# A two-layer graph kernel: node blocks of 512 rows in natural order, and the first layer's own rows turned by VectorE instead of TensorE

### What does this kernel compute?

```python
h = relu(layernorm(x))
out = h @ W_self + b_self
for r in range(3):
    agg = segment_sum(h[src] * (edge_type == r), dst)
    out = out + relu((h + agg) @ W1[r] + b1[r]) @ W2[r] + b2[r]
x = x + out                                       # first layer
h = relu(layernorm(x))
src, dst = src + loops, dst + loops               # one loop to each node
deg = segment_sum(1, dst)
norm = deg[src] ** -0.5 * deg[dst] ** -0.5
agg = segment_sum((h @ W_gcn)[src] * norm, dst) + b_gcn
x = x + agg @ W_dense + b_dense                   # second layer
```

### What was edited?

The blocks have 512 nodes, four tiles of 128, and row j*128+p of a block lies on partition p, tile j. There are still 20 blocks, and the last has 272 nodes in three tiles (128, 128, 16), so that there are 79 tiles in place of 80; TensorE works on 272 columns and three tiles there, ScalarE and VectorE still on full width in the first layer. A DMA of a block is one issue in pieces of one row, where it was two issues, of partitions 0 to 111 and 112 to 124, with four rows in a run. For blocks 1 to 19 of the first layer TensorE's `transpose` and ScalarE's copy of it to `ht` are gone: VectorE turns `h` into `ht` by 16 instructions of 32 partitions by 512 elements, put in three groups (7, 4, 5) between its hidden steps, and the layernorm of those rows stands some steps earlier. The first block is still turned by TensorE. The body of the last block but one is written out, since its successor is short.

```diff
-    P, J = 125, 4
+    P, J = 128, 4
     BN = P * J
-    NB = N // BN
+    NB = -(-N // BN)
+    LAST = N - (NB - 1) * BN
+    TAIL = [min(P, LAST - j) for j in range(0, LAST, P)]
...
-    x_blocks = x.rearrange("(b p j) d -> b p j d", p=P, j=J)
-    out_blocks = out.rearrange("(b p j) d -> b p j d", p=P, j=J)
+    assert KC * 128 == D and EJ * EP == E and BN == 2 ** 9 and 1 < len(TAIL) < J
+
+    def in_blocks(a):
+        return a[0:(NB - 1) * BN, :].rearrange("(b j p) d -> b p j d", p=P, j=J)
+
+    x_blocks, out_blocks = in_blocks(x), in_blocks(out)
...
                     def load(to, b, signal):
-                        for p0, p1 in PARTS:
-                            sp.dma_start(to[p0:p1, :, 0:D], x_blocks[b, p0:p1, :, :]).then_inc(signal, 16)
+                        sp.dma_start(to[:, :, 0:D], x_blocks[b]).then_inc(signal, 16)
+
+                    def load_tail(to, source, width, signal, n):
+                        for j in range(1, len(TAIL)):
+                            sp.dma_start(to[0:TAIL[j], j, 0:width], tail_rows(source, j)).then_inc(tail_in, 16)
+                        sp.wait_ge(tail_in, 16 * (len(TAIL) - 1) * n)
+                        sp.dma_start(to[0:TAIL[0], 0, 0:width], tail_rows(source, 0)).then_inc(signal, 16)
...
-                    def transposed(b, half, free, banks=(sum_bank[0], sum_bank[1]) * 2):
+                    def transposed_first(half):
                         for c in (2 * half, 2 * half + 1):
-                            act.wait_ge(t_done, 2 * b + half + 1)
-                            act.wait_ge(agg_added, KC * R * b)
-                            act.activation(ht[:, c, :], banks[c][:, 0:BN], ACT.Copy).then_inc(t_copied, 1)
-                        if free:
-                            act.wait_ge(*free)
+                            act.wait_ge(t_done, half + 1)
+                            act.activation(ht[:, c, :], u_bank[c][:, 0:BN], ACT.Copy).then_inc(t_copied, 1)
                         for c in (2 * half, 2 * half + 1):
-                            act.wait_ge(t_copied, KC * b + 2 * half + 2)
+                            act.wait_ge(t_copied, 2 * half + 2)
+                            act.activation(g_hi[1][:, c, :], ht[:, c, :], ACT.Copy).then_inc(self_high, 1)
...
+                    def transposed(b, half):
+                        act.wait_ge(t_done, 2 * (b + 1))
+                        act.wait_ge(z_done, STEPS * (b - 1) + 2 * KC)
+                        for c in (2 * half, 2 * half + 1):
                             act.activation(g_hi[1][:, c, :], ht[:, c, :], ACT.Copy).then_inc(self_high, 1)
...
-                    def own(b):
-                        dve.wait_ge(x_in, 32 * (b + 1))
-                        nodes.on_vector(dve, b, h)
+                    SQUARES = tuple((a, q) for a in range(P // 32) for q in range(128 // 32))
+
+                    def own_stats(b):
+                        dve.wait_ge(x_in, 16 * (b + 1))
+                        for j in range(J):
+                            taken = nodes.stats_on_vector(dve, j, h)
+                        return taken
+
+                    def own_scale(b, taken):
+                        nodes.scale_on_vector(dve, b, h, nodes.variance_on_vector(dve, b, h, taken))
+
+                    def turn(b, squares):
+                        dve.wait_ge(nodes.ready, J * (b + 1))
+                        for a, q in squares:
+                            step = dve.transpose(
+                                ht[32 * q:32 * q + 32, :, :].rearrange("p c (j a i) -> p j c a i", j=J, i=32)[:, :, :, a, :],
+                                h[32 * a:32 * a + 32, :, :].rearrange("p j (c q i) -> p j c q i", c=KC, i=32)[:, :, :, q, :])
+                        return step
...
+                            taken = own_stats(b + 1)
                         hidden(b, 4)
                         if head:
                             dve.wait_ge(z_done, KC)
                             one_hot(hot_q, iota_q, NB * J, qidx)
+                        if more_blocks:
+                            own_scale(b + 1, taken)
...
-                            own(b + 1)
+                            turn(b + 1, SQUARES[0:7])
                         hidden(b, 7)
                         if head:
                             one_hot(hot_p, iota_p, P, prt).then_inc(hots_ready, 1)
                         if more_blocks:
                             stats(R * (b + 1))
+                            turn(b + 1, SQUARES[7:11])
...
+                            turn(b + 1, SQUARES[11:]).then_inc(t_done, 2)
+                        hidden(b, 9, not more_blocks)
+                        if more_blocks:
                             transposed(b + 1, 0)
-                        hidden(b, 9, not more_blocks)
+                        hidden(b, 10, not more_blocks)
                         if more_blocks:
                             transposed(b + 1, 1)
-                        hidden(b, 10, not more_blocks)
-                        if more_blocks:
                             summed(R * (b + 1), 0, 0)
...
-                    def transpose(b, half):
-
-                        pe.wait_ge(nodes.ready, J * (b + 1))
-                        if half:
-                            pe.wait_ge(t_copied, KC * b + 2)
-                        else:
-                            pe.wait_ge(g_ready, KC * R * b)
-                        for c in (2 * half, 2 * half + 1):
-                            for j in range(J):
-                                mm = pe.transpose(sum_bank[c % 2][:, j * P:(j + 1) * P],
-                                                  h[:, j, c * 128:(c + 1) * 128], ident[0:P, 0:P])
-                        mm.then_inc(t_done, 1)
...
-                            mm = split_product(pe, hid_bank[s % 2][:, 0:BN],
+                            mm = split_product(pe, hid_bank[s % 2][:, 0:cols],
                                                (w1_hi[:, at, m * 128:(m + 1) * 128], w1_lo[:, at, m * 128:(m + 1) * 128]),
-                                               (g_hi[r][:, k, :], g_lo[r][:, k, :]), k == 0, k == KC - 1)
+                                               (g_hi[r][:, k, 0:cols], g_lo[r][:, k, 0:cols]), k == 0, k == KC - 1)
...
+                    def body(b, head=False, cols=BN, tiles=J):
                         w = R * b
                         early(b, head)
                         first(b, 8, head)
                         if head:
                             degrees()
                         second(b, 7)
+                        first(b, 9)
+                        second(b, 8, head)
+                        first(b, 10)
+                        second(b, 9)
                         if head:
                             pe.wait_ge(deg_ready, 1)
-                        transpose(b + 1, 0)
-                        first(b, 9)
-                        second(b, 8, head)
-                        transpose(b + 1, 1)
-                        first(b, 10)
-                        second(b, 9)
-                        aggregate(w + 3, 0, (t_copied, KC * (b + 2)))
+                        aggregate(w + 3, 0, (g_ready, KC * (w + 3)))
                         first(b, 11)
                         second(b, 10)
                         aggregate(w + 3, 1, (g_ready, KC * (w + 3) + 2))
                         more.on_tensor(pe, rounds, w + 3, sum_bank)
                         second(b, 11)
-                        first(b + 1, 0)
-                        own(b + 1)
+                        first(b + 1, 0, cols=cols)
+                        own(b + 1, range(tiles))
...
-                        early(b)
-                        first(b, STEPS - KC)
-                        second(b, STEPS - KC - 1)
+                        early(b, False, LAST, len(TAIL))
+                        first(b, STEPS - KC, cols=LAST)
+                        second(b, STEPS - KC - 1, tiles=len(TAIL))
                         for s in range(STEPS - KC + 1, STEPS):
-                            first(b, s)
+                            first(b, s, cols=LAST)
...
-                    with pe.Fori(1, NB - 1) as b:
+                    with pe.Fori(1, NB - 2) as b:
                         body(b)
+                    body(NB - 2, False, LAST, len(TAIL))
                     last(NB - 1)
```

More of the change, by code:

```diff
@@ L340, in build_program @@
         nodes = Nodes("nodes0", layer0, 0)
-        prt, qidx, rank = (sb(n, [P, EJ], F32, layer0) for n in ("prt", "qidx", "rank"))
-        iota_p, iota_q = (sb(n, [P, k], F32, layer0) for n, k in (("iota_p", P), ("iota_q", NB * J)))
-        deg, root, y2 = (sb(n, [P, NB * J], F32, layer0) for n in ("deg", "root", "y2"))
+        prt, qidx, rank = (sb(n, [EP, EJ], F32, layer0) for n in ("prt", "qidx", "rank"))
+        with ExitStack() as at:
+            iota_p, iota_q = (sb(n, [EP, k], F32, at) for n, k in (("iota_p", P), ("iota_q", NB * J)))
+        root, y2, deg = (sb(n, [P, NB * J], F32, layer0) for n in ("root", "y2", "deg"))
```

(76 more changed lines are left out.)

174 lines of the change are left out of this document (87 added, 87 removed).

### What does the profiler show before the change?

One profiled execution on the slowest core, in us unless ns is written; L12 is line 12 of the kernel. 1 busy time (PEld: TensorE's weight loads), 2 busy tenths in 40 slices (PEclk: granted clock), 3 DMA queues, 4 the chain that ended last, 5 costly groups with the idle time before them and its releaser, 6 DMA issues.

```text
span 2026.9 us, 27756 instructions
## 1 busy us (share of the span) xinstructions
PE 2000.3 (99%) x8960; PEld 1617.5 (80%) x8960; DVE 1194.4 (59%) x2472; ACT 880.5 (43%) x1485; POOL 357.7 (18%) x386
## 2 busy tenths in 40 slices
PE   7999999999999999999999999999999998999999
PEld 5778888888888888888888888888888886888887
DVE  6755555555555555556555555555455635778885
ACT  4534344353443434434434344344343435565563
POOL 1101101101011010110110101101101013755552
PEclk9999999999999999999999999999999998999999
DMA  5310202202012022020220211202202024456563
GB/s 173 111 52 24 67 3 67 67 6 67 25 50 65 6 69 64 10 67 16 55 69 7 68 41 32 64 6 67 69 8 68 24 76 114 130 175 172 154 174 115
DMA packets 47136, 136.57 MB, mean 67 GB/s; under 512 B 8742, under 2 KB 8758, under 8 KB 39447
## 3 DMA queue, kind: packets, MB, share of 16 engines
q1 hardware_dynamic: 37436, 115.35, 20.2%
q0 software_dynamic: 9600, 20.59, 3.8%
q10 hardware_dynamic: 42, 0.02, 0.0%
HBM read 104.76 MB, written 42.17 MB: 72 GB/s over the span
## 4 chain that ended last, share of the span: by engine, by line
PE 95%; DVE 2%; ACT 1%; DMA 1%; issue 0%; SPq 0%; POOL 0%; POOLq 0%; DVEq 0%; ACTq 0%
PE out_bank L266 18%; PE out_bank L267 18%; PE out_bank L268 18%; PE hid_bank L266 11%; PE hid_bank L268 11%; PE hid_bank L267 10%; PE sum_bank L1127 3%; PE sum_bank L1118 2%; PE sum_bank L1261 1%; PE hid_bank L1261 1%; PE sum_bank L1254 1%; PE hid_bank L1254 1%; PE out_bank L1290 1%; DMA h<-in_x 0%; DVE w_lo L374 0%
## 5 line engine op out<-in xcount | busy, mean ns | idle before, releaser
L266 PE MATMUL hid_bank<-g_hi,w_hi 128*128 128x500 f32 x960 | 377.7, 393 | 0.0
L268 PE MATMUL hid_bank<-g_hi,w_lo 128*128 128x500 f32 x960 | 374.7, 390 | 0.0
L266 PE MATMUL out_bank<-w_hi,hid_hi 128*125 128x512 f32 x944 | 374.4, 397 | 0.1
L267 PE MATMUL out_bank<-w_lo,hid_hi 128*125 128x512 f32 x944 | 374.0, 396 | 0.0
L267 PE MATMUL hid_bank<-g_lo,w_hi 128*128 128x500 f32 x960 | 373.6, 389 | 0.0
L268 PE MATMUL out_bank<-w_hi,hid_lo 128*125 128x512 f32 x944 | 371.8, 394 | 0.0
L860 DVE TENSOR_TENSOR hid_lo<-hid_bank,hid_hi 128x500 fp32r<-128x500 f32 x236 | 160.2, 679 | 347.4 <-ACT hid_hi L690 347.4
L680 ACT ACTIVATE g_hi<-sum_bank 128x500 fp32r<-128x500 f32 x240 | 140.6, 590 | 314.6 <-DVE sum_bank L849 314.6
L686 ACT ACTIVATE hid_bank<-hid_bank,b_col 128x500 f32<-128x500 f32 x240 | 155.7, 649 | 241.4 <-PE hid_bank L268 241.4
L266 PE MATMUL out_bank<-ws_hi,g_hi 128*125 128x512 f32 x640 | 253.9, 397 | 3.2 <-DVE g_lo L962 2.6
L268 PE MATMUL out_bank<-ws_hi,g_lo 128*125 128x512 f32 x640 | 253.5, 396 | 0.0
(11 more groups left out here) (196 smaller groups left out, 2428.0 us busy)
## 6 DMA issues: line engine op xcount, KB each, us to landing
res<-mid SPq DMA_DIRECT2D x20, 903.0 KB
h<-in_x SPq DMA_DIRECT2D x20, 896.0 KB
res<-in_x SPq DMA_DIRECT2D x20, 896.0 KB
mid<-res SPq DMA_DIRECT2D x19, 903.0 KB
out<-res SPq DMA_DIRECT2D x19, 896.0 KB
w_whole<-in_L_gnn_W SPq DMA_DIRECT2D x6, 1024.0 KB, 14.4
res<-mid SPq DMA_DIRECT2D x20, 104.8 KB
h<-in_x SPq DMA_DIRECT2D x20, 104.0 KB
```

Of the source, the lines that this page charges most:

```text
L266: pe.matmul(bank, s_hi, m_hi, start=start, stop=False)
L267: pe.matmul(bank, s_hi, m_lo, start=False, stop=False)
L268: return pe.matmul(bank, s_lo, m_hi, start=False, stop=stop)
```

### How fast was the old version?

| what | value |
|---|---|
| time, median of 3 runs (lowest to highest) | 2026.35 us (2022.73 to 2027.74) |
| the profiled execution's own time, and its span | 2028.44 us, 2026.9 us |
| TensorE matmuls busy | 2000.3 us, 99% of the span, 8960 of them |
| TensorE weight loads busy (beside the matmuls) | 1617.5 us, 80% |
| VectorE busy | 1194.4 us, 59% |
| ScalarE busy | 880.5 us, 43% |
| GpSimd busy | 357.7 us, 18% |
| TensorE's share of the chain that ended last | 95% |
| DMA | 136.57 MB in 47136 packets |

### Did it help?

The kernel now needs 2.4% less time.

| | time, median (lowest to highest) | ratio to before, 95% interval |
|---|---|---|
| before | 2027.05 us (2022.73 to 2029.25) | |
| after | 1978.4 us (1976.7 to 1980.3) | 0.9763 (0.9744 to 0.9782) |

A forecast was written before the change was run, and what follows sets the result against it. TensorE was taken to bound the first layer. Turns 33, missing tile 14 and short matmuls 11 us less, against 14 and 2 us added, gave 42 us less: 1985 us, range 1974 to 2012 us.

The forecast's parts named there:

- the blocks at 9 us net: New blocks: 14 us less by the missing tile, 11 less in the last block, against 14 and 2 us added.
- The turns of the own rows: First layer, TensorE: removing 304 turns in 38 sets of eight, 0.86 us a set, saves 33 us.
- small waits at most: VectorE's turns between hidden steps: waits expected to be small, some 2 us in all.
- VectorE can take 16 turns to a block: First layer: 0.68 us each, 11 us a block, VectorE 67% busy; seven turns, 4.8 us, fit between steps 5.5 us apart.
- the way to the other side: Turns of some 1.4 us delay hidden steps some 3 us in two of three places; some 2085 us, slower at 0.09.
- A missing tile: One tile fewer removes 60 matmuls of 0.23 us, 12 of them in the second layer: 14 us less.
- the last block's short matmuls: Last block: 144 matmuls of `first` fall from 500 to 272 columns, distance 0.15 us by estimate: 11 us less.
- the weight load of 0.19 us, taken as a bound: Last block's short matmuls: a weight load alone is 0.19 us, one of two bounds around the 0.15 us distance.
- Twelve more columns: 12 more columns add 5 ns on 144 matmuls of `first` in each of 19 blocks: 14 us more.
- the gathering: Gathering matmuls, also with added columns: 2 us more.
- The second layer and the DMA: Smaller 2 KB DMA pieces matter in the second layer alone, where loads are issued blocks ahead: counted as nothing.

### Why was the prediction right, and which terms were off?

The time was forecast as 1985 us in a range of 1974 to 2012, 42 us less than before, and was 1978.4 us, 48.6 us less. The main cause is TensorE's own time: its matmuls were busy for 99% of the span before, and the change took 57 us of them away (2000.3 to 1943.1 us) while the rest of the span grew by only 7 us (26.6 to 33.8 us). With the turns alone put back on TensorE the kernel took 2003.6 us, so moving them is worth 25 us and the new blocks 24 us. But the sum came out better than its terms. The turns were forecast at 33 us and the blocks at 9 us net: one part was 8 us too high and the other 15 us too low, and that the total was off by only 6.6 us is in part luck.

- *The turns of the own rows cost TensorE 0.86 us for each of 38 sets, 33 us.* The price was right: 17 middle blocks were 30.6 us shorter than with the turns on TensorE, 0.90 us a set. The step that failed is "small waits at most, some 2 us in all". In the first block, where VectorE also splits the weights and builds the edge tables, the earlier layernorm and the turns made the stage 6.9 us longer than with the turns on TensorE. 2.8 us of it went when GpSimd's addition of the bias was held back behind one of these splits; the rest stayed with VectorE's load.
- *VectorE can take 16 turns to a block.* Right in the middle blocks: a turn took 0.70 us against the 0.68 us assumed, VectorE was busy for 70% of an 80 us stretch against the 67% forecast, and TensorE's busy time in that stretch was 79.97 us. The argument named the right quantity, the time between two steps, but the room was thin: the hidden part behind each group was ready 1.4, 0.6 and 1.1 us before its use. With each turn done twice the kernel took 2195.5 us; the way to the other side that the prediction gave, 2085 us, counted two places of a block where three waited, 7.3 us a block together, and it left out the clock, which was granted at 0.96 over the span.
- *A missing tile is 60 matmuls of 0.23 us, 14 us, and the last block's short matmuls give 11 us.* With the turns on TensorE in both kernels, the last block and the products of it that stand in the block ahead made the first layer 23.2 us shorter, where the forecast had 22 us in this layer (48 of the 60 matmuls, 11 us, and the short ones, 11 us). The distance of the 272-column matmuls was 0.15 us by estimate and is 0.13 us in the trace, which alone makes some 14 us for the short matmuls in place of 11; the weight load of 0.19 us, taken as a bound, is none, since it overlaps the one before it.
- *Twelve more columns cost 5 ns on every matmul of `first`, 14 us, and 2 us for the gathering.* The price was right: the distance between matmuls of `first` went from 0.228 to 0.233 us in the middle blocks. But another term was missing. With the turns on TensorE in both, the 17 middle blocks took 8.4 us more than before, not the 13 us that 0.78 us a block (144 matmuls of `first` and 12 of gathering, 5 ns each) makes. The missing term is on the side of the matmuls with 512 moving columns. The own products (`h` with W_self) started 6 ns sooner after one another (0.2324 to 0.2267 us), which is 4.4 us in these blocks, and those with W2 1 ns sooner (0.2330 to 0.2320 us), 2.0 us. With 125 of the 128 stationary columns used, and nothing else changed on TensorE, the kernel took 1987.2 us, 8.8 us more; the own products were back at 0.232 us, while those with W2 stayed at 0.2320 us, so that their 1 ns has another cause.
- *The second layer and the DMA count nothing beyond the missing tile.* The fusion and the second layer were 9.4 us shorter, and 7.6 us in the variant with the turns on TensorE, whose second layer is the same; the terms of the forecast had 2 us. 3.4 us came back with 125 columns, 2.8 us of it by longer distances; the rest stays open. The start, up to the own products of the first block, was 1.5 us shorter; VectorE's first statistics of the rows began at 7.90 us instead of 9.38 us, after the load of `h`. Which of the single DMA issue and the rows' order did that was not tried.

On the addition and the split: the Trainium skill, SBUF — State Buffer, section Who interferes with whom, says that a VectorE instruction with two SBUF inputs contends with a GpSimd instruction that reads SBUF. By the same section of the Trainium skill the shared port pair is an exclusive lock, and the order of issue decides who blocks. The traces agree: a split of 2.28 us took 5.95 us behind the addition and ended 2.15 us after it, and where the split was first the addition took 6.27 us instead of 4.63.

### What carries over to other kernels?

Where one engine is busy throughout, price a piece of its work by the distance between the starts around it, and then check room at each place where the other engine gets it, not by that engine's busy share: here 71% busy meant 0.6 us of room at the tightest place. Look at the first and the last block by themselves, since they carry set-up work that the steady block does not. Using 125 instead of 128 stationary columns cost this kernel 8.8 us beyond the tiles saved, a fifth of the gain, though only some of its matmuls got slower: measure it for each kind.

### What did the runs show of the hardware?

- VectorE's turn of 32x32 squares takes 0.70 us for 32 partitions by 512 elements, the time of an operation on 128 partitions, so turning a block of 128 by 2048 costs 11.2 us.
- A matmul with 272 moving columns started 0.13 us before the next, though each weight load is shown as 0.19 us long. In this timeline of the last block the loads overlap one another:

```profile
1620.09 0.29 PE L273 MATMUL hid_bank<-g_hi,w_hi 128*128 128x272 f32 x1
1620.10 0.19 PEld L274 LDWEIGHTS hid_bank<-g_lo,w_hi 128*128 128x128 f32 x1
1620.22 0.29 PE L274 MATMUL hid_bank<-g_lo,w_hi 128*128 128x272 f32 x1
1620.22 0.19 PEld L275 LDWEIGHTS hid_bank<-g_hi,w_lo 128*128 128x128 f32 x1
1620.35 0.29 PE L275 MATMUL hid_bank<-g_hi,w_lo 128*128 128x272 f32 x1
```

- 125 stationary columns instead of 128 made the distance of the own products 5 ns longer (0.2267 to 0.2321 us) and that of the second layer's matmuls 3 ns (0.2273 to 0.2301 us), but left that of the products with W2 at 0.2320 us. The weight loads were shown as 0.186 to 0.187 us long with 125 columns and 0.188 to 0.189 us with 128.
- With every turn done twice, waits of 1.9 to 3.5 us, three to a block of 92 us, went with a granted clock of 0.94 to 0.95 of 2.4 GHz in the stretches that held them and 0.96 over the span. The same wait does not always do it: behind one of 2.1 us the kernel after was granted 0.84 over the next 11 us, and two variants 1.00 over the next 10 us, which is a difference of 1.6 us between otherwise equal stretches.
- VectorE's operation with two SBUF inputs and GpSimd's addition behaved as if the second to start had waited for the first to end: it ended 2.15 us (VectorE, 2.28 us alone) or 4.48 us (GpSimd, 4.63 us alone) after the other.
